# A three-layer decoder block: the second norm's factors by quads and by POOL's power, and norm weights multiplied in as the first projection is emptied

## The chip, the cores and the metric

The kernel runs on one core of one Trainium2 chip. The metric is the device time of one execution in microseconds. The engines are named as in the profile: PE (TensorE), DVE (VectorE), ACT (ScalarE), POOL (GpSimd) and SP (SyncE, which only issues transfers here). They run their own instruction lists in order and meet at semaphores.

## The reference, cut to what matters

The input x holds 16 sequences of 128 tokens with 128 channels. Three sublayers follow each other, each behind a layer norm (mean and variance over the channels, eps 1e-5) and each added to x:

```
x = x + attn(layernorm(x))          # state-space layer
x = x + xattn(layernorm(x), ctx)    # retention with 16 heads, keys and values from ctx
x = x + ffn(layernorm(x))           # quantised linear, conv over tokens, silu, quantised linear

attn:  z, v, B_raw, C_raw, dt, A, trap, angle = split(x @ W_in.T)
       B = B_raw / sqrt(mean(B_raw^2) + eps) * B_norm_w + B_bias      # same for C with its own weights
       rotate the first 64 channels of B and C by cumsum(angle); scan over tokens -> y
       y = y / sqrt(mean(y^2) + eps) * out_norm_w * silu(z);  return y @ W_out.T
ffn:   act_quant(x) = round(x * 127/max|x|) / (127/max|x|)             # per token
       weight_quant(w) = clip(round(w / mean|w|), -1, 1) * mean|w|     # ternary weights
       h = silu(conv3(act_quant(x) @ weight_quant(w1).T));  return act_quant(h) @ weight_quant(w2).T
```

All of it is float32 to the last rounding; the output is x after the three sums.

## The kernel before

The 16 sequences are the unit of work, numbered n = 0 to 15; a sequence's 128 tokens lie on the 128 partitions. Four of them make a quad (QUAD = 4, index g; NQ = 4, b = place in the quad). Nothing plans the order: each engine has its list written out by hand, and helpers `held` and `due` put in the waits. Stages, in the order in which they run:

1. **First norm and small projection.** DVE takes `bn_stats`, makes `xn` (L742), PE turns it (L1121), ACT copies it to `xnT` (four slots, L459), PE multiplies with `w_bcs` into banks 2 and 3 (L1133), DVE copies the 308 columns to `bcs` (L776), ACT squares the B and C parts out of `bcs` (L464, L466). POOL copies each `xnT` to `xnT_all` (L295) for later. Behind these copies stand POOL's three products for the bias matrix `mb` (L304 to L308), which wait for the second group of loads (`w1_loaded`).
2. **Features.** Softplus, angles, sines, cumulative sums: one chain over DVE, ACT and PE.
3. **B and C normed and turned, large projection.** DVE forms `bcn` = `bcs` x factor x `nw_row` (L856), the dot product (L862) and half of the rotation (L868); POOL does the other half (L319 to L326). ACT fetches `xnT` back from `xnT_all` (L513); PE multiplies it with `w_big` (L1172) and turns `bcn` (L1182, L1183); ACT keeps both results (L523, L524, L530).
4. **The gram loop**, n = 0 to 15 with later parts skewed behind. PE: gram (L1221), bias products (L1193), decay exponents, weighted values (L1234), turning (L1242), output product (L1249). DVE: `wgt` (L918), `kq` (L885), y (L926), y times gate (L930), then the sum into x and its statistics (L909, L721). POOL: `kq`'s constant channels (L338) and two products with the values. ACT: exponential (L557), squares of y (L563), copies. Once in a quad ACT takes a square root (`y_norm`, L551), with a table load before and after it, and DVE its reciprocal (`y_factor`, L904). At n = 1 and n = 2 DVE also makes the ternary weights `w1` (L950 to L952) and `w2b` (L954 to L956).
5. **The second norm.** After all 16 sums: `mean_var(1)`, ACT's square root, `recip_std(1)`, `nmr` (L960), then ACT writes `xn` of the first quad (L584), PE turns it, ACT keeps it (L591), and PE makes the first queries, keys and values (L1290, L1292).
6. **The retention loop**, n = 0 to 15. POOL: sum of the position terms (`xpos_sum`, L375) and the outer product in two halves (L386); once in a quad it adds the bias to x (`stream_bias`, L368). PE: running sums (L1300), reduction (L1309). DVE: position terms (`xpos`, L968, L970), products with the queries (L980, L986). From n = 8 the third norm runs inside it by quads: DVE's `second_sum` and `third_moments`, which ends in a reciprocal square root written out as a bit trick and three Newton steps (L1023 to L1031), POOL's `third_norm` (L397) and `quantised` (L407, L413), and DVE's `magnitudes` (L1038 to L1040).
7. **The feed-forward part.** 16 hidden pieces m (quad x 128 hidden channels): PE `hidden` (L1361), ACT `conv_middle` (L636), DVE `conv_sides` (L1047, L1049), ACT `silu` (L644). Then for each sequence k: PE turns it (L1373), DVE `hidden_scale` (L1056 to L1061), ACT `rounded` (L650), PE turns back (L1383), ACT `turned_back` (L657), PE `ffn_out` (L1396), POOL `output_scale` (L420), DVE `final_sum` (L1067). The quads 2 and 3 of the third norm are worked off between them. SP stores pairs of sequences.

## Time and profile before

| what | value |
|---|---|
| median of 3 runs | 301.21 us (299.67 to 301.59) |
| profiled execution | 300.78 us |
| its span | 298.9 us |
| busy share PE / DVE / ACT / POOL | 75% / 83% / 55% / 59% |
| DMA queue 1 | 7.5% of 16 engines, nearly all in the first 22 us |

The profiled execution's own time is 1.9 us more than the span, which runs from the first to the last instruction. The shares are averages over seven stages, each with its own limit; the stage table among the rows below is the thing to read. In the tables "busy" is time in which an engine executes an instruction; "[0.66 <-PE bank L1221]" behind an instruction is the idle time of its engine before it and what ended it.

### The profile page before, as it was taken

What the parts mean: (1) busy time and instruction counts of PE and PEld (TensorE: products, weight loads), DVE (VectorE), ACT (ScalarE), POOL (GpSimd) and SP (SyncE); (2) the same over time, 40 slices, a digit from 0 to 9 for tenths busy, and PEclk for the clock granted to TensorE, in tenths of its full rate; (3) what the DMA queues carried; (4) which work ended last, traced back from release to release, by engine and by line L of the source; (5) the groups of instructions that cost most, each with busy time, mean ns of one, the idle gap of its engine ahead of it and who ended that gap; (6) DMA issues with size and microseconds to landing.
All of it is one profiled execution on the core that took longest, in us unless ns stands there. A gap on an engine that the chain in (4) does not pass through costs nothing. (4 is left out here: it accounts for less than half of the span.)

```text
span 298.9 us, 4639 instructions
## 1 busy us (share of the span) xinstructions
PE 222.8 (75%) x1291; PEld 157.8 (53%) x1299; DVE 247.6 (83%) x617; ACT 164.5 (55%) x393; POOL 176.6 (59%) x242
## 2 busy tenths in 40 slices
PE   0785359998669999994599998887859437776473
PEld 0542344457569999994355655545335214444371
DVE  4577999997998999997277979999987888899952
ACT  1399557964127364555332545280148932999754
POOL 7135017786858777740299999599886467301110
PEclk9999576999999999999589999999979985999857
DMA  7570000000000000000010000000000000001011
GB/s 196 142 218 15 20 2 0 1 2 2 0 0 2 2 0 3 0 4 0 2 33 14 25 9 18 11 0 0 0 1 3 0 1 0 0 21 35 18 37 35
DMA packets 10865, 6.53 MB, mean 22 GB/s; under 512 B 2237, under 2 KB 10199, under 8 KB 10841
## 3 DMA queue, kind: packets, MB, share of 16 engines
q1 hardware_dynamic: 10840, 6.24, 7.5%
q8 instruction: 11, 0.18, 0.2%
q14 instruction: 14, 0.11, 0.1%
HBM read 5.19 MB, written 1.05 MB: 21 GB/s over the span
## 5 line engine op out<-in xcount | busy, mean ns | idle before, releaser
L386 POOL TENSOR_TENSOR zv<-zv 128x512 f32<-128x512 f32 x32 | 39.9, 1268 | 1.3
L338 POOL TENSOR_TENSOR kq<-rotT,hb_col 64x1024 f32<-64x1024 f32 x16 | 30.3, 1893 | 11.6 <-PE bank L1221 8.8
L1300 PE MATMUL bank<-zv,upper 128*128 128x512 f32 x64 | 32.1, 613 | 2.9 <-POOL zv L386 2.9
L1361 PE MATMUL bank<-vc,w 128*128 128x512 f32 x32 | 18.8, 672 | 13.8 <-DVE rotT L1049 13.8
L980 DVE TENSOR_TENSOR zv<-bank,zv 128x512 f32<-128x512 f32 x32 | 21.0, 682 | 6.3 <-PE bank L1300 6.1
L420 POOL TENSOR_SCALAR hdq<-hm,wsc 128x1 f32<-128x1 f32 x16 | 4.5, 284 | 32.8 <-DVE hm L1059 32.8
L604 ACT ACTIVATE zv<-bank 128x128 f32<-128x128 f32 x16 | 4.4, 275 | 35.3 <-DVE zv L970 17.9
L1309 PEld LDWEIGHTS bank<-ident,zv 128*128 128x128 f32 x128 | 17.2, 200 | 11.2 <-DVE zv L986 6.9
L885 DVE TENSOR_TENSOR kq<-bank,rotT 64x512 f32<-64x512 f32 x32 | 21.9, 686 | 1.0 <-PE bank L1193 0.4
L1221 PE MATMUL bank<-kq 128*128 128x128 f32 x128 | 17.3, 278 | 6.5 <-DVE kq L885 6.5
L397 POOL TENSOR_SCALAR bcs<-x,mv,rstd 128x128 f32<-128x128 f32 x16 | 13.1, 832 | 13.6 <-DVE rstd L1031 13.6
L1309 PE MATMUL bank<-ident,zv 128*128 128x128 f32 x128 | 18.0, 286 | 3.7 <-DVE zv L986 3.7
L557 ACT ACTIVATE dec<-bank 128x512 f32<-128x512 f32 x16 | 9.6, 597 | 19.7 <-PE bank L1205 19.6
L1300 PEld LDWEIGHTS bank<-zv,upper 128*128 128x128 f32 x64 | 11.4, 193 | 16.0 <-POOL zv L386 11.9
L1172 PE MATMUL bank<-w_big,xnT 128*128 128x512 f32 x32 | 18.6, 667 | 1.4 <-ACT xnT L513 1.4
L1221 PEld LDWEIGHTS bank<-kq 128*128 128x128 f32 x128 | 15.6, 192 | 7.5 <-DVE kq L885 7.2
L986 DVE TENSOR_TENSOR zv<-zv 128x512 f32<-128x512 f32 x16 | 17.7, 1104 | 0.5
L319 POOL TENSOR_TENSOR rt<-bcn,feat 128x128 f32<-128x128 f32 x16 | 6.9, 434 | 18.6 <-DVE dotq L862 18.6
L1193 PE MATMUL bank<-featT,mb 128*128 128x128 f32 x128 | 16.9, 275 | 0.0
L1234 PE MATMUL bank<-vc,wgt 128*128 128x128 f32 x128 | 16.9, 275 | 0.0
L1234 PEld LDWEIGHTS bank<-vc,wgt 128*128 128x128 f32 x128 | 16.7, 192 | 0.4
L650 ACT ACTIVATE kq<-bank,eps,hr 128x512 f32<-128x512 f32 x16 | 12.5, 780 | 6.6 <-DVE hr L1061 6.2
(247 smaller groups left out, 698.1 us busy)
## 6 DMA issues: line engine op xcount, KB each, us to landing
x<-in_x_dram SPq DMA_DIRECT2D x4, 256.0 KB, 3.5
hbs_row<-in_ctxT_dram SPq DMA_DIRECT2D x16, 64.0 KB, 1.9
out_dram<-xo SPq DMA_DIRECT2D x8, 128.0 KB, 1.8
w<-in_w_dram SPq DMA_DIRECT2D x2, 256.0 KB, 3.0
hb_row<-in_hb_row_dram SPq DMA_DIRECT2D x1, 260.0 KB
hbs_row<-in_hbs_row_dram SPq DMA_DIRECT2D x1, 260.0 KB
w_big<-in_w_big_dram SPq DMA_DIRECT2D x1, 256.0 KB, 2.9
w_q<-in_w_q_dram SPq DMA_DIRECT2D x1, 256.0 KB, 2.8
```

The costliest lines, as they stand in the source:

```text
L338: gp.tensor_tensor(kq[rows, :, n % 2, :].rearrange("p (k h) s -> p k h s", k=2), rotT[rows, :, n, :].unsqueeze(2).broadcast_to([D - 2 * RO ...
L386: gp.tensor_tensor(outer[:, n % 2, half_, :].rearrange("p r (h e) -> p r h e", e=XE), keys[:, half_].unsqueeze(3).broadcast_to([128, XE // ...
L885: ve.tensor_tensor(kq[rows, i::2, n % 2, :].rearrange("p (k j) s -> p k j s", k=2), bank[0][side, :].rearrange("p (k j s) -> p k j s", k=2 ...
L980: ve.tensor_tensor(prod[:, half_, :].rearrange("p r (h e) -> p r h e", e=XE), bank[4 + 2 * (n % 2) + i][:, :].rearrange("p (r h e) -> p r ...
L986: ve.tensor_tensor(part[:, n % 2], prod[:, 0:XE // 2, :], prod[:, XE // 2:XE, :], ALU.add)\
L1172: pe.matmul(bank[4 + b % 2][:, :], xnT[:, b, :], w_big[:, :], start=True, stop=True)\
L1193: mm = pe.matmul(bank[0][:, i * S:i * S + S], mb[:, 2 * i:2 * i + 2, :].rearrange("p i d -> p (i d)"), featT_[:, n, :], start=True, stop=True)
L1221: mm = pe.matmul(bank[2 + n % 2][:, h * S:h * S + S], kq[:, h, n % 2, :], kq[:, H + h, n % 2, :], start=True, stop=True)
L1234: mm = pe.matmul(bank[4 + n % 2][:, h * S:h * S + S], wgt[:, n % 2, h, :], vc[:, n, pair], start=True, stop=True)
L1300: pe.matmul(bank[4 + 2 * (n % 2) + i][:, :], upper[:, :], half_.rearrange("p r d -> p (r d)"), start=True, stop=True).then_inc(s["csum_psu ...
L1309: mm = pe.matmul(bank[1][:, b * S:b * S + S], part[:, n % 2, r, :], ident[:, :], start=(r == 0), stop=(r == XE // 2 - 1))
L1361: pe.matmul(bank[2 + m % 3][:, :], w1[:, c * 128:c * 128 + 128], xdT[:, QUAD * g:QUAD * g + QUAD, :].rearrange("p b s -> p (b s)"), start= ...
```

## The change

- `nw_row` becomes `nwx`, 308 columns wide: the norm weights in the first 256, ones in the rest. DVE empties the small projection with a product with `nwx` where it copied, ACT squares the unweighted values straight from the bank (now four banks, 2 to 5), and `bcn` is one `tensor_scalar` with the factor. `nwx` is loaded in the first group of loads and `w_big` in the second.
- ACT writes `xnT_all` itself; POOL's copies (L295) and ACT's fetches (L513) are gone.
- In the gram loop POOL makes the factors of y and, by quads, of the second norm, with the operation `pow` and exponent -0.5; ACT's four square roots with their table loads and DVE's reciprocals are gone. DVE makes the moments of the second norm by quads (`second_moments`) inside the loop.
- The ternary weights are made by ACT in eight passes, one for each n from 1 to 8.
- The first steps of the retention loop (`xn2`, turning, first two `qkv`, first `xpos`, `values_kept`) stand inside the last turns of the gram loop.
- The third norm's reciprocal square root is a POOL `pow` too; L1023 to L1031 shrink to one DVE instruction.
- The feed-forward part has another order on all four engines.

```diff
-            sp_.dma_start(w_big[...], a["w_big"]).then_inc(s["w0_loaded"], 16)
+            sp_.dma_start(nwx[:, 0:2 * D].rearrange("p (k d) -> p k d", k=2), a["nw_row"].partition_broadcast(128))\
+                .then_inc(s["w0_loaded"], 16)
+            sp_.dma_start(w_big[...], a["w_big"]).then_inc(s["w1_loaded"], 16)
...
-            def keep_normed(g, first):
...
+            def y_factor(g):
+
+                quad = slice(QUAD * g, QUAD * g + QUAD)
+                gp.wait_ge(s["y_sq"], QUAD * g + QUAD)
+                gp.tensor_scalar(ystd[:, quad], ssy[:, quad], 1.0 / DI, EPS, ALU.mult, ALU.add).then_inc(s["yv_ready"], 1)
+                gp.wait_ge(s["yv_ready"], g + 1)
+                gp.tensor_tensor(yr[:, quad], ystd[:, quad], nwt[:, 3], ALU.pow).then_inc(s["yr_ready"], 1)
+                gp.wait_ge(s["yr_ready"], g + 1)
+
+            def second_factor(g):
+
+                quad = slice(QUAD * g, QUAD * g + QUAD)
+                gp.wait_ge(s["ln2_var"], g + 1)
+                gp.tensor_tensor(rstd[:, 1, quad], nw2[:, quad], nwt[:, 3], ALU.pow).then_inc(s["ln2_pow"], 1)
+                gp.wait_ge(s["ln2_pow"], g + 1)
+                gp.tensor_tensor(nmr[:, quad], mv[:, 1, quad, 0], rstd[:, 1, quad], ALU.mult).then_inc(s["nmr_ready"], 1)
+                gp.wait_ge(s["nmr_ready"], g + 1)
...
             for n in range(B):
+                if n % QUAD == 1 and n >= QUAD:
+                    gp.wait_ge(s["vc_ready"], 2 * n)
+                    y_factor(n // QUAD - 1)
+                if n % QUAD == 2 and n >= 2 * QUAD:
+                    gp.wait_ge(s["vc_ready"], 2 * n)
+                    second_factor(n // QUAD - 2)
                 if n + 1 < B:
                     constant_channels(n + 1)
                 scale_values(n)
+            gp.wait_ge(s["vc_ready"], 2 * B)
+            second_factor(NQ - 2)
+            y_factor(NQ - 1)
...
-            stream_bias(0)
             for n in range(B):
...
                 outer_product(n)
+                if n == 0:
+                    second_factor(NQ - 1)
+                    stream_bias(0)
...
-            third_norm(3)
-            quantised(3)
             for n in range(B):
                 output_scale(n)
+                if n == 0:
+                    third_norm(3)
+                if n == 2:
+                    quantised(3)
...
-                act.activation(junk[:, b, 0, :], bcs[:, n, CB:CB + D], ACT.Square,
+                act.activation(junk[:, b, 0, :], bank[2 + b][:, CB:CB + D], ACT.Square,
...
+            decays(0)
+            for n in range(B + 3):
+                if n + 1 < B:
+                    decays(n + 1)
+                if 1 <= n <= 8:
+                    ternary(n - 1)
+                if 1 <= n <= B:
+                    y_squares(n - 1)
...
+                if 11 <= n < 11 + QUAD:
+                    xn2(n - 11)
+                if n == B - 1:
+                    act.wait_ge(s["gram_psum"], B)
+                    xn2T_copy(0)
+                if n >= B + 1:
+                    values_kept(n - B - 1)
...
-            for k in range(-HC, B + 1):
-                if k == 0:
-                    xdT_copy(2)
-                if k == 4:
+            for k in range(B + 1):
+                if k == 5:
                     xdT_copy(3)
                 if k + 6 < B:
                     conv_middle(k + 6)
+                if k >= 1:
+                    turned_back(k - 1)
+                if k == 1:
+                    xdT_copy(2)
                 if 0 <= k < B:
                     rounded(k)
                 if k + 4 < B:
                     silu(k + 4)
-                if k >= 1:
-                    turned_back(k - 1)
...
-                    ve.tensor_copy(bcs[:, n, :], bank[2 + b % 2][:, 0:WB]).then_inc(s["bcs_ready"], 1)
+                    ve.tensor_tensor(bcs[:, n, :], bank[2 + b][:, 0:WB], nwx[...], ALU.mult).then_inc(s["bcs_ready"], 1)
...
-                        ve.scalar_tensor_tensor(out=bcn[:, b, k, :], in0=bcs[:, n, k * D:k * D + D],
-                                                scalar=bcr[:, n, k:k + 1], in1=nw_row[:, k, :],
-                                                op0=ALU.mult, op1=ALU.mult).then_inc(s["bcn_ready"], 1)
+                        ve.tensor_scalar(bcn[:, b, k, :], bcs[:, n, k * D:k * D + D], bcr[:, n, k:k + 1], None, ALU.mult)\
+                            .then_inc(s["bcn_ready"], 1)
...
-                if n >= 5:
+                if 5 <= n < B + 1:
                     first_sum(n - 5)
+                    if n >= 2 * QUAD and n % QUAD == 0:
+                        second_moments(n // QUAD - 2)
+                if n >= B and n < B + 2:
+                    xpos(n - B)
+                if n == B + 2:
+                    for m in range(B - QUAD, B):
+                        first_sum(m)
+                    second_moments(NQ - 1)
...
+            conv_sides(1)
             third_moments(2)
             group_factor(NQ - 1)
-            for k in range(-HC, B + 2):
-                if k == -3:
-                    magnitudes(2)
-                if k == -2:
-                    second_sum(3)
-                    third_moments(3)
-                if k == 0:
+            conv_sides(2)
+            conv_sides(3)
+            second_sum(3)
+            magnitudes(2)
+            conv_sides(4)
+            for k in range(B + 2):
+                if k == 2:
                     magnitudes(3)
                 if 0 <= k < B:
                     hidden_scale(k)
+                if k == 0:
+                    third_moments(3)
...
+                if n == B - 1:
+                    xn2_turned(0)
                 if 1 <= n <= B:
                     weighted_values(n - 1)
+                if n == B:
+                    pe.wait_ge(s["wv_ready"], 1)
+                    qkv(0)
+                    qkv(1)
```

`second_moments` is six DVE instructions on 128x4 values (two sums, a difference, two products, one variance), in three groups with a wait between them.

## Rows read from the trace of the kernel before

**Rows 1.** Busy time by stage: stretch, its length, engines, granted clock, DMA share, GB/s.
```profile
8.70:27.50 18.80, 16.16 (x56) 8.91 (x56) 12.44 (x37) 14.49 (x83) 8.02 (x19) 1.00 0.48 132
...
42.00:67.50 25.50, 23.80 (x92) 12.26 (x91) 24.62 (x88) 20.85 (x68) 19.22 (x49) 0.87 0.00 1
67.50:88.40 20.90, 14.31 (x121) 12.86 (x121) 18.68 (x32) 5.55 (x11) 15.77 (x15) 1.00 0.00 1
88.40:134.00 45.60, 45.34 (x405) 43.89 (x411) 42.22 (x81) 26.18 (x68) 32.55 (x32) 1.00 0.01 2
134.00:152.00 18.00, 11.15 (x52) 7.86 (x50) 9.34 (x32) 8.86 (x25) 4.11 (x4) 0.72 0.03 7
...
180.00:222.00 42.00, 31.99 (x146) 20.17 (x145) 40.16 (x91) 15.15 (x26) 36.96 (x39) 0.98 0.02 5
222.00:252.00 30.00, 17.96 (x70) 10.33 (x69) 24.21 (x74) 17.96 (x23) 18.43 (x28) 0.84 0.00 1
```

**Rows 2.** Timeline of stage 1: start, duration, engine, line, tiles, idle before.
```profile
20.16 0.28 ACT L459 ACTIVATE xnT<-bank 128x128 f32<-128x128 f32 x1
20.33 0.30 ACT L464 ACTIVATE junk<-bcs 128x128 f32<-128x128 f32 x1
...
24.20 1.26 POOL L304 TENSOR_TENSOR hb_row<-hb_row,fm 64x512 f32<-64x512 f32 x1
```

**Rows 3.** Timeline of stages 2 and 3, DVE and PE.
```profile
37.80 0.48 DVE L822 TENSOR_SCALAR w_out<-w_out,onw 128x128 f32<-128x128 f32 x2
42.02 0.61 DVE L856 SCALAR_TENSOR_TENSOR bcn<-bcs,bcr,nw_row 128x128 f32<-128x128 f32 x2
45.88 0.91 DVE L856 SCALAR_TENSOR_TENSOR bcn<-bcs,bcr,nw_row 128x128 f32<-128x128 f32 x2
...
44.29 2.04 PE L1172 MATMUL bank<-w_big,xnT 128*128 128x512 f32 x2 [1.44 <-ACT xnT L513]
```

**Rows 4.** Timeline of the gram loop's first turns, DVE and PE.
```profile
76.19 2.20 DVE L950 TENSOR_SCALAR w<-w,wrc 128x512 f32<-128x512 f32 x1
...
75.09 1.16 PE L1221 MATMUL bank<-kq 128*128 128x128 f32 x8
...
88.38 1.16 PE L1221 MATMUL bank<-kq 128*128 128x128 f32 x8 [2.25 <-DVE kq L885]
...
92.48 1.06 PE L1221 MATMUL bank<-kq 128*128 128x128 f32 x8
```

**Rows 5.** Timeline of POOL in the gram loop's steady part.
```profile
97.70 1.89 POOL L338 TENSOR_TENSOR kq<-rotT,hb_col 64x1024 f32<-64x1024 f32 x1 [0.66 <-PE bank L1221]
```

**Rows 6.** POOL's smallest arithmetic instruction, by line and shape: count, busy, mean ns, idle.
```profile
L420 POOL TENSOR_SCALAR hdq<-hm,wsc 128x1 f32<-128x1 f32 x16 | 4.5, 284 | 32.8 <-DVE hm L1059 32.8
```

**Rows 7.** Timeline between gram loop and retention loop, DVE and POOL.
```profile
136.00 0.42 DVE L926 TENSOR_TENSOR zv<-bank,zv 128x256 f32<-128x256 f32 x1
...
152.91 2.27 POOL L386 TENSOR_TENSOR zv<-zv 128x512 f32<-128x512 f32 x2
155.15 1.72 POOL L368 TENSOR_TENSOR x<-x,o_b 128x512 f32<-128x512 f32 x1
```

**Rows 8.** Waits of POOL from 152 to 222 us: total, times, longest.
```profile
POOL bcs L397 <- DVE rstd L1031: 4.5, 2, 3.0
```

**Rows 9.** Timeline of DVE, a small instruction inside the third norm of quad 0.
```profile
190.11 1.12 DVE L1013 TENSOR_TENSOR ma<-st 128x4 f32<-128x4 f32 x1
```

**Rows 10.** Timeline of the third norm of quad 2 and the feed-forward part, DVE and ACT.
```profile
233.45 0.17 DVE L1023 TENSOR_SCALAR nwt<-mv 128x4 f32<-128x4 f32 x1
...
235.64 0.16 DVE L1031 SCALAR_TENSOR_TENSOR rstd<-nwt 128x4 f32<-128x4 f32 x1
...
251.65 0.69 DVE L1056 TENSOR_REDUCE hm<-bank 128x1 f32<-128x512 f32 x1 [0.16 <-PE bank L1373]
...
296.32 0.35 DVE L1067 SCALAR_TENSOR_TENSOR xo<-bank,hdq,x 128x128 f32<-128x128 f32 x1 [0.81 <-PE bank L1396]
...
287.49 0.68 ACT L657 ACTIVATE dec<-bank,eps 128x512 bf16<-128x512 f16 x1
```

More of the change, by code:

```diff
@@ L504, in _ @@
                                bank[2 + i][0:12, :].bitcast(BF16), ACT.Copy).then_inc(s["cumT_ready"], 1)
-            def fetch_normed(n, b, first):
-                if first and b == 0:
-                    act.wait_ge(s["xnT_kept"], B)
-                    act.wait_ge(s["bcs_psum"], B)
-                held(act, s["big_psum"], n - 3, first)
-                act.activation(xnT[:, b, :], xnT_all[:, n, :], ACT.Copy).then_inc(s["xnT_fetched"], 1)
-            def fetch_start():
-                for b in range(QUAD):
-                    fetch_normed(b, b, True)
             def turned(g, first, last):
@@ L930, in gated_values @@
                 ve.tensor_tensor(yg[:, n % 2, :], y[:, n, :], sz[:, n, :], ALU.mult).then_inc(s["yg_ready"], 1)
[L932 removed]
+            for n in range(B + 3):
                 if n < B:
@@ L1131, in project @@
                     pe.wait_ge(s["xnT_ready"], n + 1)
-                    held(pe, s["bcs_ready"], n - 1, first and b < 2)
-                    pe.matmul(bank[2 + b % 2][:, 0:WB], xnT[:, b, :], w_bcs[:, :], start=True, stop=True)\
+                    held(pe, s["bc_sq"], 2 * n - 6, first)
+                    pe.matmul(bank[2 + b][:, 0:WB], xnT_all[:, n, :], w_bcs[:, :], start=True, stop=True)\
                         .then_inc(s["bcs_psum"], 1)
```

242 lines of the change are left out of this document (120 added, 122 removed).

## The prediction, made before the result was known

> **What bounds the kernel now.** I read the busy time by stage first, since one share for the whole span hides seven limits. In the first projection ACT is the fullest engine, 14.49 of 18.80 us; from 42 to 67.5 it is DVE and PE together; from 88.4 to 134 PE is busy 45.34 of 45.60 us; from 134 to 152 nobody is; from 180 to 222 DVE and POOL share the limit; from 222 to 252 DVE has 24.21 of 30 us and the rest are half idle [rows 1]. Then I read the timeline of each seam for what ended the idle time. The reader should see in it that one thing repeats: a small serial piece on one engine (a square root for all sequences, a Newton chain, a weight rounding) holds back a loop that another engine bounds.
>
> **The change part by part.** The sum is made against the profiled execution's 300.78 us (span 298.9), 0.43 under the median of 301.21.
>
> *First projection, loads.* Emptying by a product of bank and `nwx` should cost what the copy costs, as one operand lies in the bank; 0. ACT's squares read the bank: 0.28 against 0.30 to 0.31 us where the source is SBUF [rows 2], 32 times at most 0.03, so up to -0.8. Against it, POOL's three products of 1.26 us no longer stand behind its copies, which held them to 24.20 us [rows 2]; they now start when the loads end and meet DVE's `xn`. Bounds -0.8 and +1.6; I take 0. On SP `nwx` takes `w_big`'s place as the last load of the first group and is half its size; `w_big` is first wanted at 44.29 us [rows 3], far behind the second group. Its cost is 0, hidden by stage 2.
>
> *B and C, large projection.* PE's first large product waited 1.44 us for ACT's fetch [rows 3]; that goes, and ACT is rid of 16 copies. DVE's pair for `bcn` took 0.61 us alone and 0.91 beside POOL; a pair of `tensor_scalar` of that size took 0.48 [rows 3]. So 0.13 to 0.16 x 16 = 2.1 to 2.6 us on DVE. PE, which followed DVE at the end, starts earlier by about as much; I take -2.2 (bounds -1.0 and -3).
> The pair grew by 0.30 us just where POOL works, so something of POOL's holds it. The Trainium skill (SBUF — State Buffer, section "SBUF: two separate sides") says that one pair of ports is locked for a whole instruction, by a DVE instruction with two SBUF inputs or one in a two-port mode. By that rule a `tensor_scalar` on SBUF data waits for POOL as the old one did, so only its own shorter run is won; the rule forbids a gain of 0.4 for each pair, which one might read from 0.91 and 0.48, and the sum would be as above.
>
> *Ternary weights.* Six DVE instructions leave, the first of 2.20 us [rows 4]. PE's gram products start at 75.09, 88.38 and 92.48: two turns took 13.29 us and the next, without this work, 4.10 [rows 4]. Two at 4.10 are 8.20, so -5.1; the first lacks the output product, so I take -5.3. The eight ACT passes (128x512; ACT has 5.55 busy of 20.90 us there [rows 1]) fall into ACT's idle time before it squares y. If that cover were gone, each would delay `y_squares` and with it only `y_factor`.
>
> *Additions to the gram loop.* `y_factor` needs y of a quad that PE has only just finished, so POOL, which today runs ahead and idles 0.66 us a turn [rows 5], is stopped until then. Behind it are queued `constant_channels` (1.89 us, wanted by PE's gram product) and both products with the values. Followed through the turn: gram product to y squared 4.6 us, factor 1.0, 1.89 channels: 7.5, and the gram product that needs them is due after two turns, 8.0. It just fits. `second_factor` comes one turn later and fits as barely. DVE gets six small instructions at n = 8 and 12, about 0.9 us with their waits; it has about 0.2 us of slack a turn (3.8 of 4.0), PE's queue another 0.4. I take +1.0 for all of this.
> *The power* is in no row. POOL's smallest arithmetic is 0.28 us [rows 6], its longest here 1.89 [rows 5]. On 4 values a partition I take 0.5, near the small one; both ends stay for the range.
>
> *Second norm.* Today from the last y (136.00 us plus 0.9 for its product with the gate) to POOL's end of `stream_bias(1)` at 155.15 + 1.72 = 156.87 it takes 20.0 us [rows 7]. New: one sum 0.6, moments 0.9 (DVE at 1.5), POOL `second_factor(2)` 1.0, `y_factor(3)` 1.0, position sum 0.7, outer product 2.27: 7.5 after the gate. DVE meanwhile: two `xpos` 1.6, wait for the factor of y until 3.5, four sums 2.5, moments 0.9: 6.9, so nothing waits long for it. Then `second_factor(3)` 1.0, bias 1.3, second position sum and outer product 3.0, bias 1.7: 13.9 to 14.0. So -6.0. What is late next is POOL itself, the limit of the loop that follows. PE's four transposes before the last gram turns cost 0.5, inside the 1.0 above.
>
> *Third norm, quads 0 and 1.* POOL waited 4.5 us for the Newton chain [rows 8]; two powers give 1.0 back, and DVE's share is removed too; -3.0, with a little kept for DVE being late anyway.
>
> *Feed-forward part.* A Newton chain without POOL beside it runs from 233.45 to 235.80, 2.35 us [rows 10]; two of them: -4.7, less two powers that mostly pass beside DVE's work. The new order brings hidden pieces to ACT and PE before they are needed; DVE idles 5.8 of 30 us from 222 to 252 [rows 1], of which I take 1.5. `third_moments(3)` and `magnitudes(3)` only move behind the first `hidden_scale` (251.65 [rows 10]): 0. At the end `turned_back` (0.68 [rows 10]) no longer stands behind `rounded` for the last sequences: three or four times 0.6, -2.0. Sum -8.2.
>
> Total: -2.2 - 5.3 + 1.0 - 6.0 - 3.0 - 8.2 = -23.7; 300.78 - 23.7 = 277.1, and with the 0.43 to the median **277.5 us**.
>
> **The rivals.**
> *POOL's power is dear.* About 11 of 12 powers stand where PE or POOL itself waits (3 + 2 in the loop without slack, 3 in the seam, 3 in the third norm). At 1.2 us each: 11 x 0.7 = +7.7, 285. For it: no row shows one, and POOL's arithmetic is the slowest of the three engines. Against: four values.
> *The small moments collide with POOL.* One such instruction took 1.12 us instead of about 0.15 beside POOL [rows 9]. If DVE's moments at n = 8 and 12 are each held by the 1.89 us product and `xn` by the three of 1.26, that is 2 x 1.9 + 1.6, so +5 and 282. By the Trainium skill's lock (same page and section) this is what two SBUF inputs beside a running POOL instruction give; for it speaks that POOL has hardly an idle moment left.
> *The feed-forward order gives nothing.* Quad 3's third norm now stands behind `output_scale(0)` and its quantising behind `output_scale(2)`; if `hidden(12)` then waits, the 1.5 and the 2.0 go and a stall of 1 us comes: 282.
> *Slower than before.* One mechanism: the power takes 3 us. At the same 11 places (P - 0.5) x 11 = 24 gives P = 2.7 us as the point where all is lost; at 3.1 the time is 306. Against it: more than the longest POOL instruction here, 1.89.
> *The change does nothing.* Nearly excluded, since the removed waits end stages; it needs another wait in each of them.
>
> **How the numbers follow.** Forecast 0.60 (its own range 272 to 283), dear power 0.13, collision 0.10, order 0.10, slower 0.05, nothing 0.02. Low end: power at 0.3 and no loss in the gram loop, about -2.5 and -1, loads -0.8, a better tail; 271. High end: the dear power with 2 more, 287. About 1% (3 us) is what a measurement of this kernel can tell from no change. Faster by more 0.93, within 0.03, slower 0.04.
>
> **What would show it.** `pow` on POOL under 0.6 us each; gram products 4.0 us apart from n = 3 on, with no step above 4.5 at n = 9 and 13; 14 us instead of 20.0 between the last y and POOL's second bias; no ACT table load in the gram loop; POOL's wait for quads 0 and 1 of the third norm under 1.5 us in all; the first `hidden_scale` 45 to 47 us before the last `final_sum`. The prediction is wrong if the power is above 1 us, if PE shows idle time before gram products at n = 6, 10, 11 or 14, or if the feed-forward part keeps its length.

## The result, and the profile after

The changed kernel takes **287.5 us** (median of 4 executions, 286.3 to 291.3), against 301.4 for the kernel before in the same comparison: a ratio of **0.953** (95% interval 0.945 to 0.961). It is faster by 13.9 us where 23.7 were forecast; 277.5 was predicted and the range ended at 287.0.

The profiled execution took 288.63 us with a span of 286.8, against 300.78 and 298.9 before. Both spans can be cut at the same events. The first three rows run from gram product 0 to 4, from 4 to 15, and from the last y to the end of POOL's second bias. The other four run to the end of the last outer product, to the first `hidden_scale`, to the thirteenth, and to the end of the last `final_sum`. The granted clock is the share of full speed at which PE was allowed to run; 1.00 is full. Stretches of the kernel before, busy time and count by engine, granted clock, DMA share:

```profile
67.63:88.38 20.75, 14.16 (x120) 12.73 (x120) 18.53 (x32) 5.42 (x11) 15.77 (x15) 1.00 0.00 1
88.38:132.45 44.07, 43.81 (x391) 42.36 (x397) 40.75 (x77) 25.23 (x64) 32.55 (x32) 1.00 0.01 2
136.00:156.87 20.87, 14.02 (x54) 8.75 (x53) 11.78 (x33) 9.22 (x25) 8.90 (x9) 0.75 0.05 13
156.87:224.15 67.28, 55.48 (x249) 34.69 (x248) 60.45 (x122) 25.93 (x45) 61.69 (x61) 0.97 0.03 9
224.15:251.65 27.50, 16.24 (x64) 9.12 (x63) 22.65 (x70) 16.82 (x22) 15.93 (x26) 0.86 0.00 1
251.65:285.70 34.05, 23.12 (x161) 14.97 (x160) 29.32 (x68) 29.24 (x47) 7.53 (x20) 0.90 0.07 20
285.70:296.67 10.97, 7.04 (x56) 5.52 (x54) 5.98 (x18) 6.11 (x9) 1.13 (x4) 0.66 0.08 25
```

The same stretches of the changed kernel:

```profile
66.82:81.93 15.11, 13.73 (x119) 12.72 (x120) 11.62 (x26) 7.34 (x15) 12.61 (x12) 1.00 0.01 1
81.93:128.03 46.10, 44.80 (x394) 42.57 (x397) 41.58 (x86) 21.86 (x66) 40.06 (x42) 1.00 0.01 1
132.08:149.66 17.58, 10.21 (x44) 6.14 (x45) 12.79 (x36) 6.63 (x18) 12.56 (x15) 0.95 0.05 15
149.66:215.91 66.25, 57.71 (x258) 37.32 (x256) 54.16 (x100) 27.90 (x47) 64.16 (x63) 0.96 0.03 9
215.91:236.68 20.77, 16.70 (x60) 10.12 (x60) 16.71 (x38) 13.82 (x19) 11.40 (x19) 0.84 0.00 1
236.68:274.93 38.25, 25.77 (x161) 15.88 (x160) 31.45 (x79) 29.20 (x46) 14.24 (x29) 0.86 0.06 18
274.93:284.59 9.66, 5.80 (x56) 4.41 (x54) 6.05 (x18) 6.22 (x9) 1.13 (x4) 0.85 0.09 29
```

Read down the lengths. The forecast of -2.2 in the first row is 0 for the first projection and -2.2 for B, C and the large projection. What is saved and lost adds up to the 12.1 us between the two spans:

| stretch | before to after | difference | forecast |
|---|---|---|---|
| start to gram product 0 | 67.63 to 66.82 | -0.8 | -2.2 |
| gram product 0 to 4 (ternary weights) | 20.75 to 15.11 | -5.6 | -5.3 |
| gram product 4 to 15, and to the last y | 47.62 to 50.15 | +2.5 | +1.0 |
| seam of the second norm | 20.87 to 17.58 | -3.3 | -6.0 |
| retention loop (third norm, quads 0 and 1) | 67.28 to 66.25 | -1.0 | -3.0 |
| feed-forward part, three stretches | 72.52 to 68.68 | -3.8 | -8.2 |
| sum | | -12.1 | -23.7 |

POOL's part of the seam, in order of time, answers to [rows 7]:

```profile
134.51 1.01 POOL L364 TENSOR_TENSOR rstd<-nw,nwt 128x4 f32<-128x4 f32 x1 [3.87 <-DVE nw L938]
135.89 0.19 POOL L355 TENSOR_SCALAR ystd<-ssy 128x4 f32<-128x4 f32 x1
136.17 1.01 POOL L357 TENSOR_TENSOR yr<-ystd,nwt 128x4 f32<-128x4 f32 x1
138.06 2.31 POOL L410 TENSOR_TENSOR zv<-zv 128x512 f32<-128x512 f32 x2
142.32 1.02 POOL L364 TENSOR_TENSOR rstd<-nw,nwt 128x4 f32<-128x4 f32 x1 [1.95 <-DVE nw L938]
148.39 1.27 POOL L392 TENSOR_TENSOR x<-x,o_b 128x512 f32<-128x512 f32 x1
```

The power takes 1.01 us where 0.5 was taken. POOL also waits 1.95 us for DVE. DVE's four first sums there take 0.84, 0.98, 0.92 and 0.33 us (0.34 alone): the first stands beside POOL's position sum, the second and third beside the outer product. `y_factor` and `second_factor` come to 1.35 us each with their syncs.

In the gram loop PE starts product 11 only when POOL's channels, which stand behind a power, are done; product 15 has the same 0.51 us:

```profile
109.02 1.90 POOL L334 TENSOR_TENSOR kq<-rotT,hb_col 64x1024 f32<-64x1024 f32 x1
...
111.01 1.13 PE L1256 MATMUL bank<-kq 128*128 128x128 f32 x8 [0.51 <-issue]
```

The third norm of quad 0 on POOL, first in the kernel before, then in the changed one:

```profile
194.19 3.25 POOL L397 TENSOR_SCALAR bcs<-x,mv,rstd 128x128 f32<-128x128 f32 x4 [2.98 <-DVE rstd L1031]
...
184.58 1.02 POOL L419 TENSOR_TENSOR rstd<-nwt 128x4 f32<-128x4 f32 x1 [0.77 <-DVE nwt L1067]
185.71 3.60 POOL L424 TENSOR_SCALAR bcs<-x,mv,rstd 128x128 f32<-128x128 f32 x4
```

And quad 3 in the changed feed-forward part, where DVE waits for POOL behind the power:

```profile
239.37 1.03 POOL L419 TENSOR_TENSOR rstd<-nwt 128x4 f32<-128x4 f32 x1
...
243.70 0.69 DVE L1073 TENSOR_REDUCE am<-bcs 128x4 f32<-128x512 f32 x1 [0.88 <-POOL bcs L424]
```

### The profile page after: what moved, and what is told of

It is laid out like the page before. It is cut to its first block, busy times and chain, and to the rows that moved or that the text cites. A ratio compares the mean times of both kernels' runs of the same rounds, so it can differ in the third digit from the quotient of the medians.

```text
span 286.8 us, 4584 instructions
## 1 busy us (share of the span) xinstructions
PE 222.5 (78%) x1291; PEld 159.1 (55%) x1299; DVE 232.3 (81%) x582; ACT 155.7 (54%) x373; POOL 187.6 (65%) x248
## 4 chain that ended last, share of the span: by engine, by line
PE 50%; DVE 19%; POOL 14%; issue 9%; ACT 5%; SPq 2%; DMA 1%; POOLq 0%; DVEq 0%; ACTq 0%
PE bank L1326 6%; PE bank L1207 5%; PE bank L1256 5%; PE bank L1269 5%; PE bank L1228 5%; POOL zv L410 4%; POOL bcs L424 3%; PE bank L1335 3%; PE bank L1169 2%; PE bank L1387 2%; POOL zv L399 2%; POOL bcs L440 2%; PE bank L1238 2%; DVE rotT L1082 1%; DVE hm L1091 1%
## 5 line engine op out<-in xcount | busy, mean ns | idle before, releaser
L1326 PE MATMUL bank<-zv,upper 128*128 128x512 f32 x64 | 33.6, 640 | 9.6 <-POOL zv L410 9.6
L1024 DVE TENSOR_TENSOR zv<-bank,zv 128x512 f32<-128x512 f32 x32 | 21.6, 687 | 10.2 <-PE bank L1326 9.5
L1335 PEld LDWEIGHTS bank<-ident,zv 128*128 128x128 f32 x128 | 19.0, 215 | 7.8 <-issue 7.8
L315 POOL TENSOR_TENSOR rt<-bcn,feat 128x128 f32<-128x128 f32 x16 | 7.5, 470 | 22.5 <-DVE dotq L898 22.5
L1387 PE MATMUL bank<-vc,w 128*128 128x512 f32 x32 | 19.5, 706 | 1.5 <-ACT vc L640 1.4
L1256 PE MATMUL bank<-kq 128*128 128x128 f32 x128 | 17.5, 280 | 2.3 <-DVE kq L949 1.3
L1335 PE MATMUL bank<-ident,zv 128*128 128x128 f32 x128 | 19.1, 298 | 0.0
L1207 PE MATMUL bank<-w_big,rotT 128*128 128x512 f32 x32 | 18.3, 656 | 0.0
L1030 DVE TENSOR_TENSOR zv<-zv 128x512 f32<-128x512 f32 x16 | 16.1, 1005 | 0.5
L648 ACT ACTIVATE rotT<-bank,cw 128x512 f32<-128x512 f32 x16 | 12.4, 779 | 7.0 <-PE bank L1387 7.0
L1228 PEld LDWEIGHTS bank<-featT,mb 128*128 128x128 f32 x128 | 15.6, 192 | 0.0
```

What stands on the lines that cost most here:

```text
L1024: ve.tensor_tensor(prod[:, half_, :].rearrange("p r (h e) -> p r h e", e=XE), bank[4 + 2 * (n % 2) + i][:, :].rearrange("p (r h e) -> p r ...
L1030: ve.tensor_tensor(part[:, n % 2], prod[:, 0:XE // 2, :], prod[:, XE // 2:XE, :], ALU.add)\
L1207: pe.matmul(bank[4 + b % 2][:, :], xnT_all[:, n, :], w_big[:, :], start=True, stop=True)\
L1228: mm = pe.matmul(bank[0][:, i * S:i * S + S], mb[:, 2 * i:2 * i + 2, :].rearrange("p i d -> p (i d)"), featT_[:, n, :], start=True, stop=True)
L1256: mm = pe.matmul(bank[2 + n % 2][:, h * S:h * S + S], kq[:, h, n % 2, :], kq[:, H + h, n % 2, :], start=True, stop=True)
L1326: pe.matmul(bank[4 + 2 * (n % 2) + i][:, :], upper[:, :], half_.rearrange("p r d -> p (r d)"), start=True, stop=True).then_inc(s["csum_psu ...
```

## The experiments

Four series. Each time is a median; where the kernel before ran beside it, the ratio follows with its interval. Executions of one and the same kernel fall 1 to 5 us apart, in most of them with TensorE's granted clock (last experiment), and the changed kernel itself had medians of 287.5 and 289.6 us. So sizes below are taken from stretches of the profiles, and the clock is given where it matters.

### The power

**The power by itself.** Behind the last final sum:

```diff
+            for op in (ALU.pow, ALU.mult):
+                for w in (1, 4, 16, 64, 256):
+                    gp.tensor_tensor(pr[:, 2, 0:w], pr[:, 0, 0:w], pr[:, 1, 0:w], op)
```

> The changed kernel with eleven instructions more on POOL behind the last final sum, when every other engine is done: power and product, each on 1, 4, 16, 64 and 256 values a partition (128 partitions). It measures the disputed cost by itself. Theory A (the power has a fixed price that does not depend on its size up to 4 values): 1.0 us at 1 and at 4, against 0.2 us for the product. Theory B (the price is by element, about 0.25 us for each value): 0.25 at 1, 1.0 at 4, 4 at 16. The span gets longer by the added instructions; that is no result.

One line of the kernel, seen in a window on each instruction; durations are in ns, and the last two rows are products:

```profile
L481 POOL TENSOR_TENSOR bcn<-bcn x1: 582/582/582, 286.9 to 286.9; 128x1 f32<-128x1 f32 x1
L481 POOL TENSOR_TENSOR bcn<-bcn x1: 1014/1014/1014, 287.6 to 287.6; 128x4 f32<-128x4 f32 x1
L481 POOL TENSOR_TENSOR bcn<-bcn x1: 2899/2899/2899, 288.7 to 288.7; 128x16 f32<-128x16 f32 x1
L481 POOL TENSOR_TENSOR bcn<-bcn x1: 41235/41235/41235, 302.3 to 302.3; 128x256 f32<-128x256 f32 x1
L481 POOL TENSOR_TENSOR bcn<-bcn x1: 202/202/202, 343.8 to 343.8; 128x4 f32<-128x4 f32 x1
L481 POOL TENSOR_TENSOR bcn<-bcn x1: 723/723/723, 344.8 to 344.8; 128x256 f32<-128x256 f32 x1
```

Neither theory holds: 0.58 us for one value a partition, and (2899 - 1014) / 12 = 0.157 us for each value between 4 and 16, (41235 - 2899) / 240 = 0.160 from there on. So about 0.4 + 0.16 x values, an estimate from these rows; at 4 values 1.01, five times a product.

**A product for each power.** All three `ALU.pow` become `ALU.mult` with 0.0005 in place of -0.5.

> The changed kernel with POOL's twelve powers replaced by products of the same tiles (a small constant stands in for the exponent, so no norm factor is right; nothing else changes). It takes the power's price away, 1.02 us down to about 0.20 each. Theory A (the power's price is the main cause of the miss: nearly all twelve stand on paths): 7 to 9 us under the changed kernel, about 279 to 281. Theory B (most powers are covered or replaced by another wait; the miss lies in DVE and POOL holding each other and in the feed-forward loop): 4 us or less, 283.5 or more. In the stages by theory A: gram turns 10, 11, 14 and 15 fall from 4.2 to 4.8 us to 4.0 to 4.2 (-2), seam -2.4, retention -1.6, feed-forward -1.

Its factors are wrong, so only its times are read. 286.1 us, 0.948 (0.942 to 0.953): a gain of 1.4 us on 287.5 for taking away some 10 us of POOL work. By its total, theory B. By its stretches, both are right in their place:

```profile
82.77:133.15 50.38, 45.46 (x398) 42.61 (x397) 46.76 (x85) 21.25 (x63) 38.20 (x46) 1.00 0.01 2
137.79:152.92 15.13, 10.20 (x43) 6.30 (x44) 12.10 (x36) 6.63 (x18) 10.01 (x15) 0.92 0.06 18
152.92:217.26 64.34, 55.99 (x258) 35.40 (x256) 55.91 (x100) 27.34 (x47) 62.24 (x63) 0.99 0.03 9
```

The seam gains 2.45 us and the retention loop 1.9, but the gram loop takes 50.38 us where the changed kernel has 46.10, with less work in it. DVE is busy 5 us longer there. POOL and DVE of this kernel at that place:

```profile
105.39 0.20 POOL L357 TENSOR_TENSOR yr<-ystd,nwt 128x4 f32<-128x4 f32 x1
105.67 1.90 POOL L334 TENSOR_TENSOR kq<-rotT,hb_col 64x1024 f32<-64x1024 f32 x1
...
105.84 1.76 DVE L933 TENSOR_SCALAR mv<-ma 128x4 f32<-128x4 f32 x1
110.30 1.54 DVE L991 TENSOR_TENSOR bcs<-zv 128x256 f32<-128x256 f32 x1
```

A DVE instruction of 0.17 us that starts 0.17 us behind POOL's product ends with it: 105.84 + 1.76 = 107.60, and 105.67 + 1.90 = 107.57. The gate product of sequence 8, beside POOL's next product of that size, takes 1.54 us against 0.42. In the changed kernel, the power stands where the product would have started, and DVE's moments run beside it untouched:

```profile
103.03 1.02 POOL L357 TENSOR_TENSOR yr<-ystd,nwt 128x4 f32<-128x4 f32 x1
103.80 0.17 DVE L933 TENSOR_SCALAR mv<-ma 128x4 f32<-128x4 f32 x1
```

The Trainium skill (SBUF — State Buffer, section "SBUF: two separate sides") has DVE with two SBUF inputs, or in a two-port mode, and GpSimd lock one pair of ports for a whole instruction. The 1.76 us agree with it. The 0.17 us beside a power with two SBUF inputs of its own do not.

**Products and a filler.** If that is phase and no matter of the values, any POOL time of the same length must repair it. Each factor in the gram loop is followed by

```diff
+                for i in range(3):
+                    gp.tensor_tensor(sml[:, i], nwt[:, 3], nwt[:, 3], ALU.mult).then_inc(s["filled"], 1)
+                    gp.wait_ge(s["filled"], fill[0])
```

> As the kernel with products for all powers, and in the gram loop each of the five factors is followed by three small products on a scratch tile of POOL's own (about 0.28 us each with their waits), which nobody reads. POOL's time per turn is then nearly that of the changed kernel, without a power. Theory phase (with the power gone POOL's 1.89 us product started 1 us earlier and fell on DVE's short instructions, which waited for its end): the gram loop from product 4 to 15 takes 46 to 47 us again, not 50.4, and DVE's gate products and first sums are under 1 us each. Rival (the wrong factors or the products themselves slow the loop): 50 us or more.

```profile
81.98:128.41 46.43, 44.80 (x393) 42.56 (x397) 41.95 (x86) 21.88 (x66) 38.94 (x57) 1.00 0.01 2
```

46.43 us: useless work of 0.8 us, five times, makes the loop 4 us shorter, and the whole 281.6 us (0.933, interval 0.926 to 0.940) against 286.1. The stretches behind the loop have the lengths of the kernel with products alone within 0.1 us. All gate products are under 0.8 us again. The phase theory holds.

**A product outside the gram loop only.**

```diff
-gp.tensor_tensor(yr[:, quad], ystd[:, quad], nwt[:, 3], ALU.pow)
+gp.tensor_tensor(yr[:, quad], ystd[:, quad], *((nwt[:, 3], ALU.pow) if g < 3 else (sml[...], ALU.mult)))
...
```

> The changed kernel with a product (0.2 us) in place of POOL's power (1.02 us) in the seam and in the third norm only: the last quad's factor of y, the second norm's quads 2 and 3, and all four quads of the third norm, seven powers; the five in the gram loop stay. Those seven factors are wrong, the rest is computed. Theory spacer (in the all-product kernel the power's price was won outside the gram loop, and lost in it only because POOL's 1.89 us products then fell on DVE's short instructions): the gram loop keeps its 46.1 us from product 4 to 15, and the rest gains what it gained there, 2.4 in the seam, 1.9 in the retention loop, 1 to 3 in the feed-forward part: 5 to 7 us under the changed kernel, 280 to 281.5. Rival (the power is cheap to remove nowhere; what the all-product kernel won outside came from its later gram loop): 284.5 or more.

282.4 us, 0.936 (0.932 to 0.940), 5.1 under the changed kernel's 287.5; the seven factors are wrong here too. Its gram loop keeps 46.09 us, the seam has 15.12 (-2.46, which is 3 x 0.82), the retention loop 64.34 (-1.9), first `hidden_scale` to the thirteenth 37.22 (-1.0). The seven powers outside the loop cost 5 us together, 0.7 each of the 0.82 by which they differ from a product. Had the power taken the 0.5 us of the forecast, 7 x 0.51 x 0.7 / 0.82 = 3 us of the 10 would be explained.

### The start and the seam

**POOL's rotation products late.**

```diff
             gp.wait_ge(s["w1_loaded"], W1)
+            gp.wait_ge(s["bcs_ready"], B)
             nr = 2 * ROT
```

> POOL's three products on the rotation tables (1.26 us each) wait until the first projection has been emptied, where POOL is idle for 15 us. Theory hold (DVE's normalising of x is held by POOL's products, 0.9 to 1.03 us for one in place of 0.34): the last angle product of the first projection comes 1.2 to 1.9 us earlier and the whole is that much faster, about 286. Rival (the projection is late because x and the norm weights land later): 0 to 0.3 us.

The changed kernel's POOL and DVE in the first projection:

```profile
18.40 1.26 POOL L300 TENSOR_TENSOR hb_row<-hb_row,fm 64x512 f32<-64x512 f32 x1 [12.44 <-DMA nindb<-in_nindb_dram]
...
18.86 0.89 DVE L776 TENSOR_SCALAR xn<-x,mv,rstd 128x128 f32<-128x128 f32 x1
21.28 1.03 DVE L776 TENSOR_SCALAR xn<-x,mv,rstd 128x128 f32<-128x128 f32 x1
```

Three of DVE's `tensor_scalar` take 0.89, 0.92 and 1.03 us and not 0.34. With the products late all take 0.34, and the projection (first product to the last one's end) has 13.1 us and not 14.5. That is more than chance: over all profiles of this document the projection takes 14.2 to 15.7 us in the twelve with the products early and 13.1 to 13.7 in the four with them late, 1.5 us between the means. Gram product 0 starts at 66.37, in two kernels with the changed kernel's start measured beside it at 67.86 and 67.98, but in others with that start from 66.57 on. Median 288.3, 0.950 (0.946 to 0.955), which is too coarse for it. The hold is shown by the durations, and the gain in the projection is about 1.5 us.

**The norm weights' own wait.**

```diff
-                .then_inc(s["w0_loaded"], 16)
+                .then_inc(s["nwx_set"], 16)
...
-        W0, W1, W2 = 16 * 7, 16 * 18, 16 * 8
+        W0, W1, W2 = 16 * 6, 16 * 18, 16 * 8
...
                     ve.wait_ge(s["bcs_psum"], n + 1)
+                    if first and b == 0:
+                        ve.wait_ge(s["nwx_set"], 17)
...
-            ve.wait_ge(s["nwx_set"], 1)
```

> The load of the norm weights no longer belongs to the group that PE and DVE wait for ahead of everything: DVE waits for it only before it empties the first projected sequence. Theory: PE's first product comes 0.5 to 0.7 us earlier and the whole is 0.5 to 0.7 us faster. Rival: what comes late is x itself, so DVE's statistics end no earlier and nothing is won (within 0.2 us).

PE's first product starts at 9.43 us, in the three other kernels measured beside it at 10.10 to 10.16: 0.7 us. Over all profiles it starts at 9.0 to 9.5 in the four with the own wait and at 9.7 to 10.2 in the twelve without. Gram product 0 starts at 67.14; as kernels with one and the same start have it anywhere from 66.57 to 67.98, it does not show whether the 0.7 us are kept. Median 288.4, 0.957 (0.949 to 0.966): the total does not resolve it either.

**Factors behind the constant channels.**

```diff
             for n in range(B):
+                if n + 1 < B:
+                    constant_channels(n + 1)
+                if n % QUAD in (1, 2) and n >= QUAD and n + 1 < B:
+                    gp.wait_ge(s["kqp_ready"], n + 2)
                 if n % QUAD == 1 and n >= QUAD:
-                    gp.wait_ge(s["vc_ready"], 2 * n)
                     y_factor(n // QUAD - 1)
                 if n % QUAD == 2 and n >= 2 * QUAD:
-                    gp.wait_ge(s["vc_ready"], 2 * n)
                     second_factor(n // QUAD - 2)
-                if n + 1 < B:
-                    constant_channels(n + 1)
```

> In the gram loop POOL computes the factor of y and the second norm's factor behind the constant channels of that turn and ahead of the products with the values; in the changed kernel they stand ahead of the channels. Theory order (the turns of 4.2 to 4.8 us come from PE waiting for channels that stand behind a power, and the values have 2 us to spare): gram turns 9 to 15 fall to 4.0 to 4.1 each, 1.6 to 2.0 us faster, about 285.7. Rival load (POOL has 4.95 us of work in two turns in a row, so the order does not matter): gain under 0.5 us.

A miss, and on the other side of both theories: 291.5 us, 0.967 (0.961 to 0.973), gram products 4 to 15 in 47.86 us. The turns from product 9 and 13 are down to 4.00 as expected, but those from 6, 7, 10, 11 and 14 take 5.15, 4.35, 4.42, 5.29 and 4.40 us: DVE's first sum of sequence 0 takes 2.07 us and four of its gate products 2.07, 1.49, 1.96 and 1.47. POOL's 1.89 us product now starts as DVE reads SBUF:

```profile
91.96 1.89 POOL L334 TENSOR_TENSOR kq<-rotT,hb_col 64x1024 f32<-64x1024 f32 x1 [0.23 <-POOL zv L348]
...
91.93 2.07 DVE L970 SCALAR_TENSOR_TENSOR x<-bcs,yr,x 128x128 f32<-128x128 f32 x1
```

The durations fit what the filler experiment shows; no run tests it for this order by itself.

**The second norm's factor for quad 2 late.**

```diff
             gp.wait_ge(s["vc_ready"], 2 * B)
-            second_factor(NQ - 2)
             y_factor(NQ - 1)
...
                 if n == 0:
+                    second_factor(NQ - 2)
                     second_factor(NQ - 1)
```

> In the seam POOL computes the factor of y for the last quad first; the second norm's factor for quad 2 comes behind the first outer product, where POOL waits 1.95 us for DVE. Theory (1.35 us of POOL's work leave the path): POOL's second bias ends 1.2 to 1.4 us earlier, about 286.2 in all. Rival (DVE, held by POOL's outer product in its four sums, sets the end of the seam; POOL then only waits longer): under 0.4 us.

The seam goes from 17.58 to 15.55 us, 2.0 less where 1.2 to 1.4 were expected: POOL's 1.95 us wait for DVE before the last factor shrank to 0.15, since the order also starts DVE's sums earlier, so that two of the four run nearly free (0.46 and 0.33 us). Median 286.9, 0.953 (0.949 to 0.957).

### The other parts, undone one by one

**Newton for the third norm.** `third_moments` and `third_norm` as in the kernel before; the rest changed.

> Undoes one part: the third norm's factors come again from DVE's Newton chain, not from POOL's power. The record's prediction priced this part at -3.0 for quads 0 and 1 and at -4.7 for quads 2 and 3, so by it this kernel is 7 us slower than the changed one, about 295. By the reading of the two traces (outer product 15 ends 8.24 us earlier where 7.2 were there already at its start) quads 0 and 1 are worth 1.0 and quads 2 and 3 at most 3.5: 290 to 292. If the power only moved the wait from DVE to POOL, 288 to 289.

292.6 us, 0.969 (0.963 to 0.974). Its stretches against those of the changed kernel, at nearly the same clock (0.96, 0.85, 0.86 and 0.96, 0.84, 0.86): retention loop 67.10 against 66.25, up to the first `hidden_scale` 22.72 against 20.77, up to the thirteenth 39.16 against 38.25. So quads 0 and 1 were worth 0.85 us, quads 2 and 3 together 2.9; the sum, 3.7, is the difference of the two profiled executions and agrees with the reading of the traces, not with the 7.7 of the prediction. The medians differ by 5.1 from the changed kernel's 287.5 and by 3.0 from its later 289.6.

**Ternary weights on DVE.** The six DVE instructions at n = 1 and 2 again, ACT's eight passes gone.

> Undoes one part: the ternary rounding of both feed-forward weights is done by DVE's six instructions in gram turns 1 and 2 again and not by ACT's eight passes. The prediction's term is 5.3 us, the two traces show 5.65 up to gram product 4: the kernel is 5 to 6 us slower than the changed one, about 293, and gram product 4 starts 5.3 to 5.7 us later. Rival: since POOL now limits gram turns 10 to 15, part of the DVE delay is made up there, and the whole costs 3 to 4 us.

294.9 us, 0.976 (0.971 to 0.982). Gram products 0 to 4 take 20.46 us against 15.11, 4 to 15 take 46.19 against 46.10: 5.35 us, and nothing is made up later in the loop. The rival falls.

**The old feed-forward order.** ACT, DVE, PE and POOL with the loops of the kernel before behind the retention loop, the power kept.

> Undoes one part: every engine's order in the feed-forward part is that of the kernel before; the third norm still takes POOL's power. The record's prediction gave the order 1.5 of idle time and 2.0 at the tail, 3.5 us: 290 us. Reading of the traces: the tail from hidden scale 12 to the last sum is 9.66 us in the changed kernel and 10.97 before, and the stretch up to hidden scale 12 is lengthened by work that only moved, so the order is worth 1.3 to 2.5: 287.5 to 289. Rival of the record (order gives nothing): 286.3 to 287.

```profile
215.74:239.96 24.22, 17.41 (x65) 10.40 (x65) 18.75 (x47) 14.28 (x20) 18.40 (x27) 0.87 0.00 1
239.96:273.35 33.39, 22.19 (x156) 14.31 (x156) 29.20 (x69) 28.51 (x46) 7.59 (x20) 0.91 0.07 21
273.35:284.70 11.35, 7.84 (x56) 6.14 (x54) 5.97 (x18) 6.10 (x9) 1.13 (x4) 0.50 0.08 25
```

292.7 us, 0.967 (0.960 to 0.975). The new order saves 3.5 us before the first `hidden_scale` and 1.7 at the tail and pays 4.9 between: 0.3 in these two executions, where this one is its kernel's quickest (288.7; the others 292.6 to 293.4, at about the same mean granted clock, so the clock does not explain them). By the medians it is worth 5.2 us, or 3.1 against the changed kernel's later 289.6. The 4.9 are no matter of the clock: the middle stretch has 38.25 us at 0.86 and 38.19 at 0.94 in two kernels with the new order. That the order helps is likely by the medians; the profiles show no more than the 0.3, and its size is open.

### Repairs

**Three repairs**: products late, own wait, factor for quad 2 late.

> Three edits together: POOL's three rotation products after the first projection, the norm weights' own wait, and the second norm's factor for quad 2 behind the first outer product. If they add: 1.3 + 0.7 + 1.3 = 3.3 us under the changed kernel, about 283. If the earlier gram loop shifts POOL's products onto DVE's short instructions, up to 2 us of it is lost: 285.

285.1 us, 0.948 (0.944 to 0.952). Gram product 0 starts at 65.57 (-1.25 on the changed kernel's profile), the seam has 15.56 (-2.0), the loop's turns are unchanged; the profiled execution is 3.7 us under that of the changed kernel. By the medians the gain is 2.4, which is the 285 of the second bound and not 283. The loss that this bound named, slower turns, is not there. The start gave less than its two parts by themselves: in the next two kernels, with the same start, gram product 0 stands at 66.3.

**The third norm's passes on ACT**, on top:

```diff
-                for b in range(QUAD):
-                    gp.tensor_scalar(x3[:, g % 2, b, :], x[:, n, :], mv[:, 2, n, 0:1], rstd[:, 2, n:n + 1], ...)
+                gp.tensor_tensor(nmr[:, quad], mv[:, 2, quad, 0], rstd[:, 2, quad], ALU.mult)
...
+            def third_normed(g):
+                for n in range(QUAD * g, QUAD * g + QUAD):
+                    act.activation(x3[:, g % 2, n % QUAD, :], x[:, n, :], ACT.Identity, scale=rstd[:, 2, n:n + 1],
+                                   bias=nmr[:, n:n + 1]).then_inc(s["x3_ready"], 1)
...
-                ve.tensor_scalar(mv[:, 2, quad, 0], ma[:, 0, quad], 0.5, None, ALU.mult).then_inc(s["small"], 1)
+                ve.tensor_scalar(mv[:, 2, quad, 0], ma[:, 0, quad], -0.5, None, ALU.mult).then_inc(s["small"], 1)
```

> The three repairs, and the third norm's four passes a quad go from POOL (3.1 to 3.6 us a quad) to ACT (about 0.28 each, as its second norm), with the product of mean and factor added on POOL (0.2). Theory POOL-bound (the retention loop is set by POOL and ACT is two thirds idle): outer product 15 ends 6 us earlier than in the repaired kernel, and the feed-forward part starts with up to 2 us less wait: about 275 to 277. Rival (with POOL out of the way, DVE's product of 0.69 us four times and 1.4 us more a turn set the loop): 2 to 4 us, 279 to 281.

288.5 us, 0.958 (0.954 to 0.962): a miss on both theories and worse than the repairs alone. The retention loop gains 2.7 us, but the stretch to the first `hidden_scale` grows from 20.76 to 27.14. DVE says where:

```profile
216.46 0.69 DVE L1085 TENSOR_REDUCE am<-bcs 128x4 f32<-128x512 f32 x1 [5.22 <-ACT bcs L641]
```

I had put ACT's passes behind two table loads of 1.28 us and a wait for PE.

**The same, ahead of the logarithm:**

```diff
                 if b == 2 and g >= 2:
+                    third_normed(g - 2)
...
                     group_factor(g - 1)
-                if b == 2 and g >= 2:
-                    third_normed(g - 2)
```

> As the kernel with the third norm on ACT, but ACT runs a quad's four passes ahead of the group norm's logarithm and exponential of that turn, not behind them. In the kernel before this one DVE's magnitudes of quad 1 waited 5.22 us for these passes, behind two table loads. Theory (only that place was wrong; POOL is relieved of 3 us a quad): the retention loop ends 2.7 us or more before that of the three repairs and the feed-forward part starts no later: 281 to 283. Rival (PE and DVE set the start of the feed-forward part in any order): 285.

```profile
147.14:207.50 60.36, 55.00 (x257) 35.95 (x256) 53.50 (x98) 28.06 (x52) 57.80 (x56) 0.98 0.03 10
```

**277.4 us**, 0.919 (0.914 to 0.924): 24.8 us under the kernel before and 12.2 under the changed kernel, both measured beside it. That is more than the 281 to 283 expected of it, and what was expected of its predecessor. The retention loop has 60.36 us where the three repairs have 66.24 at about the same clock (0.98 and 0.99), 5.9 less for 2 x 3.6 us of POOL work taken out.

**The changed kernel again.**

> The changed kernel once more, unchanged, as the measure for the kernels of this call. Both theories: 286 to 288, gram loop 46.1 us from product 4 to 15. What varies between its executions should be TensorE's granted clock behind the seam and in the feed-forward part and nothing before it.

289.6 us (286.4 to 291.0), 0.953 (0.945 to 0.960), outside the 286 to 288 expected; 286.4 at a mean granted clock of 0.947, 288.6 at 0.931, 290.7 at 0.919. Gram products 4 to 15 take 46.1 us again. The stretch from the last outer product to the first `hidden_scale`, in this execution, in that of the kernel with the ternary weights on DVE, and in that of the kernel with the products late, all three with the same instructions there:

```profile
217.26:238.79 21.53, 17.46 (x61) 10.41 (x60) 16.96 (x37) 13.83 (x19) 10.33 (x19) 0.82 0.00 1
...
221.53:243.12 21.59, 17.63 (x61) 10.45 (x60) 16.93 (x38) 13.82 (x19) 10.20 (x19) 0.81 0.01 1
...
215.69:234.23 18.54, 13.38 (x59) 7.47 (x58) 16.55 (x38) 13.71 (x19) 10.78 (x17) 1.00 0.00 1
```

The same 59 to 61 products keep PE busy for 17.5 or 13.4 us, and the stretch is 3.0 us longer at a granted 0.81 or 0.82. The changed kernel's first profile (0.84 and 20.77) has 2.2 us of this.

## Why the prediction was wrong, point by point

The direction was right and so was the sign of every term but the start's, which was taken as 0; the total was 10 us too low. Two of the prediction's own signs of being wrong came up: a power above 1 us, and PE idle before a gram product that it names, n = 11. By its own steps:

- **The power, taken at 0.5.** The step "I take 0.5, near the small one" failed. Its bounds, 0.28 and 1.89, held the 1.01 us, but the choice between them had no reason beyond size, and a power was treated as simple arithmetic. The rival "power is dear" had the mechanism and nearly the price (at 1.2, 285). It was wrong in one place: it priced all eleven powers alike. The seven outside the gram loop cost 0.7 each of 0.82. Putting products for the five inside as well made the loop 4.3 us longer, so there the time that a power takes was worth more than it cost.
- **Third norm, quads 0 and 1: -3.0, measured -0.85 to -1.0.** POOL's wait did shrink from 4.5 us to 0.77. But the step "two powers give 1.0 back" was short by the power, 2.0 us, and the four passes of `third_norm` grew from 3.2 to 3.6 us for each quad, which was in no term. The three make up the 0.9 (3.7 - 2.0 - 0.8). The kernel with the passes on ACT ahead of the logarithm shows what this part could give: 5.9 us, once POOL was relieved of work and not only of a wait.
- **Feed-forward part: -8.2, measured -3.8.** The table of stretches gives DVE's busy and idle time. Over the three stretches DVE was busy 57.95 us of 72.52 before and 54.21 of 68.68 after: its work fell by 3.7, its idle time by 0.1. So the failing steps are the 1.5 of idle time and the 2.0 at the tail: the tail did get 1.3 shorter, but DVE waits as much in all as before. Newton's 4.7 came out as 2.9 when undone. The step that `third_moments(3)` and `magnitudes(3)` "only move behind the first `hidden_scale`: 0" held for the work (1.2 and 1.0 us left the first stretch and came back in the second) and not for the wait: DVE now stands 0.9 us for POOL's `third_norm` behind a power, and more for PE. Up to the first `hidden_scale` 6.7 us were won, and 4.2 were lost again before the thirteenth. Some 2.4 us of the 4.4 that are missing hang on the clock: the kernel with the products late has 66.31 us in the same three stretches, at 1.00, 0.94 and 0.86.
- **Seam: -6.0, measured -3.3.** Half a microsecond was lost in the adding: 7.5, 1.0, 1.3, 3.0 and 1.7 are 14.5 and not 13.9 to 14.0, so the steps gave -5.5. Up to the end of the first outer product they held: 7.4 us behind the gate product where 7.5 stood. Then DVE's moments came at 9.3 and not 6.9, because POOL's position sum and outer product held three of the four sums (1.7 us) and the factor of y was late by the power. What was late next was named as POOL, rightly, but the sums were priced without the hold that [rows 9] show.
- **Gram loop: +1.0, measured +2.0, and 0.5 more up to the last y.** Turns of 4.16, 4.77, 4.17 and 4.78 us stand at n = 9, 10, 13 and 14; the text had named steps at 9 and 13. The mechanism was right ("it just fits"), the size was not: with 1.35 us for a factor it no longer fits. The collision rival put its loss here and was wrong in that: all four moments ran free (0.17 us for its fourth instruction each time). With a product of 0.20 us in the power's place two of them were held, 1.76 us each. The rival's other half, 1.6 us for `xn`, came true at the start (1.8 us over three instructions).
- **Start: 0, measured +1.2 by the end of the first projection.** Both causes behind the bounds -0.8 and +1.6 came true; the middle was taken although the upper end had a mechanism in [rows 2]. In the other executions with this start it is +1.0 to +2.4. The load of `nwx` was called free because `w_big` had room; it has another reader, the wait for everything ahead of the first product (0.7 us).
- **Right:** B and C with the large projection (-1.95 for -2.2; a pair for `bcn` beside POOL went from 0.91 to 0.63 to 0.69 us, not to the 0.48 that it takes alone), the emptying product at the copy's price (0.48), the ternary weights (-5.6 for -5.3, and 5.35 when undone), six small instructions in 0.8 us, ACT's passes under cover.

As estimates from these stretches and beside the forecast: 3 us are the power outside the loop, 3.4 the idle time of the feed-forward part, 1.7 and 1.5 the hold of DVE by POOL in the seam and at the start, 1.5 the gram loop, 0.8 the passes of the third norm, 0.7 the load, 0.5 the adding. They come to 13 us where 10 are missing, so they overlap, the power and the clock with the idle time above all; how they share it is not shown.

## What to carry to other kernels

Where no row shows the price of an operation, do not take it from the simplest one that is shown: here a power of four values took five times the product's time (1.01 against 0.20 us), and one instruction behind the last would have measured it. Before a gain on one engine is booked in a loop, look at whether the engine that bounds the loop loses work or only a wait, and check a term for idle time against the idle time afterwards. Where DVE and POOL work in one loop, read the durations of DVE's shortest instructions: their phase against POOL's long ones can decide more than POOL's load. Here five fillers of 0.8 us on POOL made a loop 4 us shorter.

## What the runs showed of the hardware

- POOL's power on float32: 0.58 us for one value a partition, 1.01 for 4, 2.90 for 16, 41.2 for 256; a product of 4 takes 0.20 and of 256 0.72.
- A power of 1.02 us did not hold DVE's `tensor_scalar` and `tensor_tensor` on SBUF beside it (0.16 to 0.17 us), while a POOL product of 1.90 us held the same `tensor_scalar` to its own end (1.76 us).
- One program, one chip: 286.4 us at a mean granted clock of 0.947, 288.6 at 0.931 and 290.7 at 0.919. The stretch behind the last outer product ran at full clock in one kernel and at 0.82 in another, after PE had in both just waited 2.35 us for POOL; what decides between them is open.
